# The gated output bias of the attention: a product of TensorE for each tile, or an addition of GpSimd for each batch

## The chip, the cores and the metric

One core of a Trainium2 chip runs the whole program in one launch. The metric is the time of the device in microseconds (us). Before the change it is 233.05 us, the median of three runs (232.77 to 234.43).

## The reference

One gated block of a vision-language model. Inputs are x (4 batches, 512 tokens, 128 columns), a context of 32 rows a batch, an additive side input for each of 16 heads, a mask, two scalar gates, and the weights. In short:

```
x = x + tanh(g_xattn) * (softmax(mask(q k^T / sqrt(8)) + side) v @ Wo.T + bo)    q from layernorm(x)
x = x + tanh(g_ffn)   * ffn(layernorm(x))      32 experts of width 64, four of them chosen for a token, and a shared one of 128
```

The change concerns one term of the first line: tanh(g_xattn) * bo, a row of 128 numbers that is added to every token.

## The kernel before

**Tiles and stages.** Tokens lie on the 128 partitions: 16 tiles of 128 tokens, four to a batch. The first stage is the attention, tile by tile; the second runs the feed-forward part as 17 units of 128 hidden columns for each batch of 512 tokens. Each float32 weight product of the second stage is made as three float16 products (high by high, high by low, low by high).

**Order of work.** Each of the five engines has its own list of instructions, written out by hand and worked through strictly in that order; engines meet through semaphores only. In the attention stage all of them go through the same steps (c, r), with c from -1 to 3 and r from 0 to 3, and one more, (4, 0). Each engine handles in a step several tiles at different points of their way: in step (c, r), with n for 4(c+1)+r, GpSimd prepares the bound of tile n, and TensorE makes the scores of tile n-1. For tile n-2 VectorE cuts the scores, takes the maximum and subtracts it (L1204, L1210, L1219), and ScalarE takes the exponential (L876). For tile n-3 TensorE transposes it (L558), ScalarE copies that (L867), and TensorE multiplies with the values (L598). For tile n-4 VectorE divides by the sums (L1177, L1185), TensorE transposes (L567) and ScalarE copies (L884). For tile n-5 TensorE multiplies with the output weights (L619).

**The output bank.** Bank 6 of PSUM collects a tile's new x from three products: the gated bias by a selector of 128 columns (L610: 64 rows, float16, high and low part of the bias in two row groups), the old x by the identity matrix in float32 (L611, two passes), and the attention by the gated output weights (L619). ScalarE copies the bank into the tile of x1 (L930). `out_bias` issues the first two, at the head of TensorE's step, ahead of the transposes of the tile two further on.

**The bias row.** Rows of small weights are loaded on all partitions. ScalarE scales the bias row by the gate on 64 partitions (L855), scales the output weights (L856) and copies bias and router bias to float16 (L858). VectorE subtracts that from the lower 32 rows to get the low part (L1334). VectorE also writes the selector (L1071 to L1074). The router's bias uses the same selector and the same tile of rows (L532).

**The norms.** A norm takes the four tiles of a batch: 0 to 3 are the first ones (of x), 4 to 7 the second ones (of x1). VectorE makes the moments, GpSimd makes of them the inverse deviation and the shift in four small instructions (L1482, L1483, L1485, L1489), and ScalarE normalises (L807), in two halves with other work between them, waiting for GpSimd ahead of the first half.

**GpSimd's list.** Within a step it stands in this order: the bound of a tile (L1576: mask bound plus side input, 128x512 float32), the low half of the side input (L1504) or of the keys (L1498) in the early steps, the low half of the queries (L1494), the routing of batch 0, the inverse deviation, and the low half of one unit's weights (L1520). In the second stage it makes the low half of each hidden unit (L1629).

**DMA.** All transfers are issued by SyncE. Batch 0 of x is the first of them.

Of the kernel before, what the change touches and what calls it, by code (L numbers as in the profile page):

```python
# [14 lines left out]
ALU = mybir.AluOpType  # L15
# [6 lines left out]
P = 128  # L22
# [46 lines left out]
def program(nc, x_d, att_d, rows_d, fside_d, mask_d, w1_d, w3_d, w2_d, fb_d, b2_d, cw_d, out_d):  # L69
    with ExitStack() as ctx:  # L70
# [18 lines left out]
        def a(name):  # L89
# [21 lines left out]
        ident16 = sb("ident16", [P, P], F16)  # L111
        bo_rows, bo_pick = sb("bo_rows", [2 * KEYS, DIM + EXPERTS], F16), sb("bo_pick", [2 * KEYS, P], F16)
        bound = sb("bound", [P, TILES * KEYS], F32)
# [69 lines left out]
        wo_gated, bo_gated = sem("wo_gated"), sem("bo_gated")  # L183
        pick_cleared, bo_pick_ready, bo_hi_ready, bo_ready = (
            sem("pick_cleared"), sem("bo_pick_ready"), sem("bo_hi_ready"), sem("bo_ready"))
        w_hi_ready, w_split = sem("w_hi_ready"), sem("w_split")
# [297 lines left out]
        def _(pe):  # L484
# [40 lines left out]
            def logits(n):  # L525
                pe.wait_ge(xt_hi_ready, n + 1)
                pe.wait_ge(xt_lo_ready, n + 1)
                if n == BATCHES:
                    pe.wait_ge(gw_split, 1)
                b = n - BATCHES  # L530
                if soon(n):
                    nc.tensor.matmul(product_bank(n)[:, 0:TE].rearrange("p (t e) -> p t e", t=TPB), bo_pick[:, :],  # L532
                                     bo_rows[:, DIM:DIM + EXPERTS].unsqueeze(1).to_broadcast([2 * KEYS, TPB, EXPERTS]),
                                     start=True, stop=True)
                for t in range(TPB):
                    out = cols(product_bank(n), t, EXPERTS)
                    th, tl = cols(xt_hi, b * TPB + t), cols(xt_lo, b * TPB + t)
                    nc.tensor.matmul(out, th, gw_hi[:, :], start=not soon(n), stop=False, skip_group_check=soon(n))
                    nc.tensor.matmul(out, th, gw_lo[:, :], start=False, stop=False, skip_group_check=soon(n))
                    mm = nc.tensor.matmul(out, tl, gw_hi[:, :], start=False, stop=True, skip_group_check=soon(n))  # L540
                mm.then_inc(logit_psum, 1)
# [58 lines left out]

            def out_bias(t):

                if not t.exists:
                    return
                if t.after(1):
                    pe.wait_ge(x1_ready, t.n)
                else:
                    pe.wait_ge(bo_pick_ready, 2)
                    pe.wait_ge(bo_ready, 1)
                nc.tensor.matmul(bank[6][:, 0:DIM], bo_pick[:, :], bo_rows[:, 0:DIM], start=True, stop=False)  # L610
                nc.tensor.matmul(bank[6][:, 0:DIM], ident, cols(x, t.n), start=False, stop=False)  # L611

# [58 lines left out]
            def step(c, r):  # L671
                out_bias(Tile(c, r, -3))
                prob_transposes(Tile(c, r, -1))
# [117 lines left out]
        def _(act):  # L791
# [61 lines left out]
            act.wait_ge(gates_ready, 1)  # L853
            bo_own = rows[0:2 * KEYS, ROW_BO:ROW_BO + DIM]
            nc.scalar.activation(bo_own, bo_own, ACT.Copy, scale=gates[0:2 * KEYS, 0:1]).then_inc(bo_gated, 1)  # L855
            nc.scalar.activation(a("wo"), a("wo"), ACT.Copy, scale=gates[:, 0:1]).then_inc(wo_gated, 1)  # L856
            act.wait_ge(bo_gated, 1)
            nc.scalar.activation(bo_rows[:, :], rows[0:2 * KEYS, ROW_BO:ROW_BO + DIM + EXPERTS], ACT.Copy).then_inc(bo_hi_ready, 1)  # L858
            copy_hi(1)
# [203 lines left out]
        def _(dve):  # L1063
# [6 lines left out]
            nc.vector.memset(b2_block[EXPERTS:2 * EXPERTS, :], 1.0).then_inc(b2_presets, 1)  # L1070
            nc.vector.memset(bo_pick[:, :], 0.0).then_inc(pick_cleared, 1)  # L1071
            dve.wait_ge(pick_cleared, 1)
            nc.vector.memset(bo_pick[0:1, :], 1.0).then_inc(bo_pick_ready, 1)
            nc.vector.memset(bo_pick[KEYS:KEYS + 1, :], 1.0).then_inc(bo_pick_ready, 1)  # L1074

# [226 lines left out]
            def step(c, r):  # L1302
# [27 lines left out]
                if (c, r) == (FIRST_C, 2):  # L1330
                    values_apart(0, 1)
                    split_lo(1)
                    dve.wait_ge(bo_hi_ready, 1)
                    nc.vector.tensor_tensor(bo_rows[KEYS:2 * KEYS, :], rows[KEYS:2 * KEYS, ROW_BO:ROW_BO + DIM + EXPERTS],  # L1334
                                            bo_rows[KEYS:2 * KEYS, :], ALU.subtract).then_inc(bo_ready, 1)
                if (c, r) == VALUES_AT:
# [130 lines left out]
        def _(pool):  # L1467
# [111 lines left out]
            def b2_parts():  # L1579
# [14 lines left out]
                nc.gpsimd.tensor_tensor(b2_split[:, :], b2_hi_part[:, :], b2_lo[:, :], ALU.add).then_inc(b2_ready, 1)  # L1594

            QUERY_LO_AT = {(0, 0): 1, (0, 3): 2, (1, 2): 3}
            SIDES_AT = {(-1, 0): 1, (-1, 1): 2, (-1, 2): 3}
            KEYS_AT = {(-1, 1): 1, (0, 1): 2, (1, 1): 3}

            def step(c, r):  # L1600
# [11 lines left out]

                if isinstance(c, int) and (c, r) in QUERY_LO_AT:
                    query_lo(QUERY_LO_AT[c, r])
                run_routes(ROUTE, c, r, (1, 2))
                n = norm_at(c, r, MOMENTS)
# [111 lines left out]
```

## Time and profile before

| what | value |
|---|---|
| median of three runs | 233.05 us (232.77 to 234.43) |
| the profiled execution: its own time, its span | 232.31 us, 230.5 us |
| TensorE products, busy | 214.0 us (93%), 1162 instructions |
| VectorE, busy | 180.7 us (78%), 466 instructions |
| ScalarE, busy | 154.7 us (67%), 311 instructions |
| GpSimd, busy | 158.1 us (69%), 211 instructions |
| bias products (L610) | 16, shown busy for 212 to 228 ns each |
| granted clock of TensorE | 0.998 of full speed |

The span is the time between the first and the last instruction. Busy times of TensorE are modelled and overlap, so distances between starts say more about it than durations. Times in the order of time are counted from the start of the span. An idle time in brackets is that of the engine just ahead of the instruction, with what ended it.

### The profile page before, as it was taken

How to read it: one execution, taken by the hardware profiler on the slowest of the kernel's cores; microseconds unless marked ns; L12 is line 12 of the kernel's file. 1: busy time of each engine (PE TensorE's matmuls, PEld its weight loads, DVE VectorE, ACT ScalarE, POOL GpSimd, SP SyncE). 2: the span in 40 equal slices, each digit the busy share in tenths (PEclk: the TensorE clock that was granted, in tenths of full speed). 3: DMA queues.
4: the chain of work that ended last, by engine and by line, in shares of the span. 5: the costliest groups of instructions: out<-in, count | busy, mean ns of one | idle time of the engine just before them, and what ended most of it. 6: DMA issues, size and time to landing. Idle time of an engine off the chain costs nothing.

```text
span 230.5 us, 4261 instructions
## 1 busy us (share of the span) xinstructions
PE 214.0 (93%) x1162; PEld 115.1 (50%) x1162; DVE 180.7 (78%) x466; ACT 154.7 (67%) x311; POOL 158.1 (69%) x211
## 2 busy tenths in 40 slices
PE   6589889999999988899999999999999999999983
PEld 2334566777786653444543444444454444454431
DVE  4568988978999827999895989876889876768771
ACT  2358476887776868575769676766766766666661
POOL 1768997998876509887663885767685765555661
PEclk9999999999999999999999999999999999999999
DMA  5996000000000437752066456064557063476301
GB/s 175 283 418 270 1 3 1 1 3 0 3 1 0 109 92 178 176 135 57 11 182 166 125 130 132 11 175 125 127 122 222 17 180 108 99 165 170 106 0 46
DMA packets 12361, 24.94 MB, mean 108 GB/s; under 512 B 1234, under 2 KB 2228, under 8 KB 12340
## 3 DMA queue, kind: packets, MB, share of 16 engines
q1 hardware_dynamic: 12340, 24.69, 39.3%
q8 instruction: 9, 0.15, 0.3%
q14 instruction: 12, 0.10, 0.2%
HBM read 23.38 MB, written 1.31 MB: 107 GB/s over the span
## 4 chain that ended last, share of the span: by engine, by line
PE 54%; POOL 11%; issue 5%; ACT 2%; DVE 1%; POOLq 0%; DVEq 0%
PE bank L486 15%; PE bank L488 15%; PE bank L487 15%; POOL side_lo L1629 7%; PE bank L598 2%; POOL w_lo L1520 2%; PE bank L558 1%; PE bank L611 1%; PE bank L629 1%; PE bank L731 1%; ACT prob_t L867 1%; POOL rstd L1485 0%; PE bank L619 0%; PE bank L517 0%; ACT xn L807 0%
## 5 line engine op out<-in xcount | busy, mean ns | idle before, releaser
L1629 POOL TENSOR_TENSOR side_lo<-prob_t,side_hi 128x512 f16<-128x512 f32 x67 | 77.5, 1158 | 42.0 <-ACT side_hi L996 40.4
L1364 DVE SCALAR_TENSOR_TENSOR bank<-bank,fb,score 128x512 f32<-128x512 f32 x63 | 47.6, 755 | 13.7 <-PE bank L488 12.5
L996 ACT ACTIVATE side_hi<-prob_t 128x512 f16<-128x512 f32 x67 | 42.0, 627 | 24.0 <-DVE prob_t L1373 23.7
L988 ACT ACTIVATE score<-bank,fb 128x512 f32<-128x512 f32 x68 | 46.3, 681 | 14.6 <-PE bank L488 14.1
L486 PE MATMUL bank<-xt_hi,w_hi 128*128 128x512 f16 x136 | 51.6, 380 | 0.0
L487 PE MATMUL bank<-xt_lo,w_hi 128*128 128x512 f16 x136 | 51.6, 379 | 0.0
L488 PE MATMUL bank<-xt_hi,w_lo 128*128 128x512 f16 x136 | 51.6, 379 | 0.0
L1373 DVE TENSOR_TENSOR prob_t<-bank,cw_all 128x512 f32<-128x512 f32 x63 | 43.6, 692 | 6.5
L486 PE MATMUL bank<-side_hi,w_hi 128*128 128x512 f16 (+1 forms) x69 | 26.0, 377 | 3.7 <-POOL side_lo L1629 3.5
L488 PE MATMUL bank<-side_hi,w_lo 128*128 128x512 f16 (+1 forms) x69 | 26.0, 376 | 0.0
L487 PE MATMUL bank<-side_lo,w_hi 128*128 128x512 f16 (+1 forms) x69 | 26.0, 376 | 0.0
L488 PEld LDWEIGHTS bank<-xt_hi,w_lo 128*128 128x128 f16 (+1 forms) x136 | 13.3, 98 | 16.0
L486 PEld LDWEIGHTS bank<-xt_hi,w_hi 128*128 128x128 f16 (+1 forms) x136 | 13.4, 98 | 15.6 <-ACT score L988 0.5
L1576 POOL TENSOR_TENSOR cw_all<-bound,fside 128x512 f32<-128x512 f32 x16 | 21.0, 1312 | 0.0
L1520 POOL TENSOR_TENSOR w_lo<-w_raw,w_hi 128x384 f16<-128x384 f32 x17 | 15.5, 913 | 8.0 <-ACT w_hi L894 8.0
L487 PEld LDWEIGHTS bank<-xt_lo,w_hi 128*128 128x128 f16 (+1 forms) x136 | 13.3, 98 | 15.2
L598 PEld LDWEIGHTS bank<-v_bd,prob_t 128*128 128x128 f32 x128 | 16.0, 192 | 3.7 <-ACT prob_t L867 2.4
L598 PE MATMUL bank<-v_bd,prob_t 128*128 128x36 f32 x128 | 16.3, 274 | 1.3 <-ACT prob_t L867 1.3
L807 ACT ACTIVATE xn<-x,shift,rstd 128x128 f32<-128x128 f32 x26 | 11.2, 485 | 6.0 <-POOL rstd L1485 3.8
L876 ACT ACTIVATE prob<-score 128x512 f32<-128x512 f32 x16 | 10.0, 627 | 6.4 <-DVE score L1219 6.4
L486 PEld LDWEIGHTS bank<-side_hi,w_hi 128*128 128x128 f16 (+1 forms) x69 | 6.7, 97 | 13.9 <-POOL side_lo L1629 6.5
L1204 DVE TENSOR_TENSOR bank<-bank,cw_all 128x512 f32<-128x512 f32 x16 | 11.0, 685 | 3.1 <-ACT gates L852 2.9
(165 smaller groups left out, 359.1 us busy)
## 6 DMA issues: line engine op xcount, KB each, us to landing
cw_all<-cw_scratch SPq DMA_DIRECT2D x24, 512.0 KB, 5.8
cw_all<-cw_scratch SPq DMA_DIRECT2D x8, 384.0 KB, 5.3
w_raw<-w_in SPq DMA_DIRECT2D x3, 960.0 KB, 10.3
x<-x_in SPq DMA_DIRECT2D x4, 256.0 KB, 7.9
cw_all<-cw_scratch SPq DMA_DIRECT2D x8, 128.0 KB, 2.8
fside<-fside_in SPq DMA_DIRECT2D x1, 768.0 KB, 9.0
y_out<-x SPq DMA_DIRECT2D x3, 256.0 KB, 6.7
att<-att_in SPq DMA_DIRECT2D x1, 512.0 KB, 5.0
```

The lines of the kernel that those rows point to most:

```text
L486: nc.tensor.matmul(out, w_h, m_h, start=start, stop=False)
L487: nc.tensor.matmul(out, w_h, m_l, start=False, stop=False)
L488: return nc.tensor.matmul(out, w_l, m_h, start=False, stop=stop)
L598: mm = nc.tensor.matmul(cols(bank[3 + t.par], ch, VCOLS), prob_t[:, t.par, ch, :], v, start=True, stop=True)
L807: ins = nc.scalar.activation(cols(xn, t), cols(src, b * TPB + t), ACT.Identity, bias=cols(shift, i, 1), scale=cols(rstd, i, 1))
L988: nc.scalar.activation(silu[:, par, :], bank[2 * par][:, :], ACT.Silu, bias=cols(fb, FB_B1 + j, 1)).then_inc(silu_ready, 1)
L996: nc.scalar.activation(h_hi[:, (b + r) % HBUFS, :], h_v[:, (b + r) % 2, :], ACT.Copy).then_inc(h_hi_ready, 1)
L1364: nc.vector.scalar_tensor_tensor(h_u[:, :], h_u[:, :], cols(fb, FB_B3 + j, 1), silu[:, par, :], ALU.add, ALU.mult).then_inc(u_ready, 1)
L1373: nc.vector.tensor_tensor(h_v[:, par, :], h_u[:, :], cwj, ALU.mult).then_inc(v_ready, 1)
L1520: nc.gpsimd.tensor_tensor(unit_weights(w_lo, j), unit_weights(w_raw, j), unit_weights(w_hi, j), ALU.subtract)\
L1576: nc.gpsimd.tensor_tensor(heads(tile_bound(t)), over_heads(cols(bound, t.n, KEYS)), heads(cols(fside, t.place, HK)), ALU.add).then_inc(bou ...
L1629: nc.gpsimd.tensor_tensor(h_lo[:, at, :], h_v[:, (b + r) % 2, :], h_hi[:, at, :], ALU.subtract)\
```

## The change

The bias product of each tile (L610) is left out. In its place GpSimd adds the gated bias row to a whole batch of x (four tiles, 128x512 float32) and writes the sum to x1, once for each of the four batches; the residual's product reads x1 where it read x. The additions stand in GpSimd's list at the steps (-1, 2), (0, 0), (1, 0) and (1, 3), behind the low half of the queries and ahead of the routing and the inverse deviation. TensorE waits for the addition of a batch ahead of its first tile. ScalarE now scales the bias row on all 128 partitions. The float16 rows keep the router's bias alone: ScalarE's copy and VectorE's low part have 32 columns where they had 160, the copy no longer waits for the scaled bias, and TensorE's waits for them move from tile 0's bias product to the first router product.

```diff
-        bo_rows, bo_pick = sb("bo_rows", [2 * KEYS, DIM + EXPERTS], F16), sb("bo_pick", [2 * KEYS, P], F16)
+        gb_rows, gb_pick = sb("gb_rows", [2 * KEYS, EXPERTS], F16), sb("gb_pick", [2 * KEYS, P], F16)
...
                 if n == BATCHES:
                     pe.wait_ge(gw_split, 1)
+                    pe.wait_ge(gb_pick_ready, 2)
+                    pe.wait_ge(gb_ready, 1)
...
-            def out_bias(t):
+            def residual_source(t):
 
                 if not t.exists:
                     return
                 if t.after(1):
                     pe.wait_ge(x1_ready, t.n)
-                else:
-                    pe.wait_ge(bo_pick_ready, 2)
-                    pe.wait_ge(bo_ready, 1)
-                nc.tensor.matmul(bank[6][:, 0:DIM], bo_pick[:, :], bo_rows[:, 0:DIM], start=True, stop=False)
-                nc.tensor.matmul(bank[6][:, 0:DIM], ident, cols(x, t.n), start=False, stop=False)
+                if t.place == 0:
+                    pe.wait_ge(x_biased, t.batch + 1)
+                nc.tensor.matmul(bank[6][:, 0:DIM], ident, cols(x1, t.n), start=True, stop=False)
...
-            bo_own = rows[0:2 * KEYS, ROW_BO:ROW_BO + DIM]
-            nc.scalar.activation(bo_own, bo_own, ACT.Copy, scale=gates[0:2 * KEYS, 0:1]).then_inc(bo_gated, 1)
+            bo_own = rows[:, ROW_BO:ROW_BO + DIM]
+            nc.scalar.activation(bo_own, bo_own, ACT.Copy, scale=gates[:, 0:1]).then_inc(bo_gated, 1)
             nc.scalar.activation(a("wo"), a("wo"), ACT.Copy, scale=gates[:, 0:1]).then_inc(wo_gated, 1)
-            act.wait_ge(bo_gated, 1)
-            nc.scalar.activation(bo_rows[:, :], rows[0:2 * KEYS, ROW_BO:ROW_BO + DIM + EXPERTS], ACT.Copy).then_inc(bo_hi_ready, 1)
+            nc.scalar.activation(gb_rows[:, :], rows[0:2 * KEYS, ROW_GB:ROW_GB + EXPERTS], ACT.Copy).then_inc(gb_hi_ready, 1)
...
+            def input_biased(b):
+
+                by_tile = lambda t: cols(t, b, SEQ).rearrange("p (t d) -> p t d", t=TPB)
+                pool.wait_ge(bo_gated, 1)
+                pool.wait_ge(x_loaded[b], 16)
+                nc.gpsimd.tensor_tensor(by_tile(x1), by_tile(x),
+                                        rows[:, ROW_BO:ROW_BO + DIM].unsqueeze(1).to_broadcast([P, TPB, DIM]), ALU.add)\
+                    .then_inc(x_biased, 1)
+
+            BIASED_AT = {(-1, 2): 0, (0, 0): 1, (1, 0): 2, (1, 3): 3}
...
                 if isinstance(c, int) and (c, r) in QUERY_LO_AT:
                     query_lo(QUERY_LO_AT[c, r])
+                if (c, r) in BIASED_AT:
+                    input_biased(BIASED_AT[c, r])
                 run_routes(ROUTE, c, r, (1, 2))
                 n = norm_at(c, r, MOMENTS)
```

## Rows read from the trace of the kernel before

**Rows 1.** Busy time (instructions) by stretch; at the end clock, DMA share, GB/s.
```profile
38.00:53.30 15.30, 15.11 (x103) 11.02 (x102) 13.23 (x32) 13.56 (x34) 14.98 (x19) 1.00 0.01 2
...
127.00:222.00 95.00, 94.89 (x449) 44.12 (x450) 77.11 (x167) 65.03 (x107) 63.06 (x77) 1.00 0.48 122
```

**Rows 2.** TensorE in order of time, tile 1: start, duration (us), instruction, [idle before].
```profile
33.41 0.31 PE L567 MATMUL bank<-att,o_n 128*128 128x128 f32 x1
33.65 0.23 PE L610 MATMUL bank<-bo_rows,bo_pick 64*128 64x128 f16 x1
33.80 0.49 PE L611 MATMUL bank<-x,att 128*128 128x128 f32 x2
34.13 0.60 PE L558 MATMUL bank<-att,prob 128*128 128x128 f32 x4
```

**Rows 3.** GpSimd's bounds, from the view of one line: ns shortest/median/longest.
```profile
L1576 POOL TENSOR_TENSOR cw_all<-bound,fside x16: 1251/1262/1729, 15.7 to 70.7; 128x512 f32<-128x512 f32 x16
```

**Rows 4.** GpSimd in order of time, from the fourth bound to norm 2's shift.
```profile
24.98 1.61 POOL L1576 TENSOR_TENSOR cw_all<-bound,fside 128x512 f32<-128x512 f32 x1
26.55 0.65 POOL L1482 TENSOR_TENSOR var_eps<-moments,eps 128x4 f32<-128x4 f32 x1
...
28.46 0.20 POOL L1489 TENSOR_TENSOR shift<-neg_mean,rstd 128x4 f32<-128x4 f32 x1
28.61 1.26 POOL L1576 TENSOR_TENSOR cw_all<-bound,fside 128x512 f32<-128x512 f32 x1
```

**Rows 5.** ScalarE and TensorE in order of time, around tile 2's exponential.
```profile
28.74 0.88 ACT L807 ACTIVATE xn<-x,shift,rstd 128x128 f32<-128x128 f32 x2 [1.62 <-POOL rstd L1485]
28.82 0.49 PE L611 MATMUL bank<-x,att 128*128 128x128 f32 x2
30.27 0.66 PE L558 MATMUL bank<-att,prob 128*128 128x128 f32 x4 [0.97 <-ACT prob L876]
```

**Rows 6.** VectorE in order of time: key products, the bias row's split, a cut.
```profile
8.92 0.68 DVE L1114 TENSOR_TENSOR kbd_hi<-k_hi,att 128x512 f16<-128x512 f16 x1
...
21.21 0.56 DVE L1334 TENSOR_TENSOR bo_rows<-rows,bo_rows 32x160 f16<-32x160 f32 x1
...
25.38 1.76 DVE L1114 TENSOR_TENSOR kbd_hi<-k_hi,att 128x512 f16<-128x512 f16 x1
...
32.36 0.70 DVE L1204 TENSOR_TENSOR bank<-bank,cw_all 128x512 f32<-128x512 f32 x1
```

**Rows 7.** GpSimd in order of time, norms 3 to 5 and its idle times.
```profile
37.92 0.20 POOL L1482 TENSOR_TENSOR var_eps<-moments,eps 128x4 f32<-128x4 f32 x1 [1.16 <-DVE moments L1092]
...
46.76 0.20 POOL L1489 TENSOR_TENSOR shift<-neg_mean,rstd 128x4 f32<-128x4 f32 x1
...
54.16 0.91 POOL L1520 TENSOR_TENSOR w_lo<-w_raw,w_hi 128x384 f16<-128x384 f32 x1 [0.89 <-ACT w_hi L894]
...
61.05 0.20 POOL L1482 TENSOR_TENSOR var_eps<-moments,eps 128x4 f32<-128x4 f32 x1 [0.81 <-DVE moments L1092]
...
62.52 0.20 POOL L1489 TENSOR_TENSOR shift<-neg_mean,rstd 128x4 f32<-128x4 f32 x1
```

**Rows 8.** ScalarE and TensorE in order of time, at norms 4 and 5.
```profile
47.48 0.87 ACT L807 ACTIVATE xn<-x,shift,rstd 128x128 f32<-128x128 f32 x2
49.32 0.28 ACT L884 ACTIVATE o_t<-bank 128x128 f32<-128x128 f32 x1 [0.45 <-PE bank L567]
52.13 1.08 PE L598 MATMUL bank<-v_bd,prob_t 128*128 128x36 f32 x8
63.15 0.87 ACT L807 ACTIVATE xn<-x,shift,rstd 128x128 f32<-128x128 f32 x2
```

**Rows 9.** Waits of TensorE and ScalarE in the third part of the attention stage.
```profile
61.40 0.66 PE L558 MATMUL bank<-att,prob 128*128 128x128 f32 x4 [0.27 <-ACT prob L876]
71.86 0.63 ACT L876 ACTIVATE prob<-score 128x512 f32<-128x512 f32 x1 [1.61 <-DVE score L1219]
```

**Rows 10.** GpSimd in order of time, at the end of the attention stage.
```profile
86.18 1.79 POOL L1520 TENSOR_TENSOR w_lo<-w_raw,w_hi 128x384 f16<-128x384 f32 x2 [6.87 <-ACT w_hi L894]
```

More of the change, by code:

```diff
@@ L183, in program @@
         wo_gated, bo_gated = sem("wo_gated"), sem("bo_gated")
-        pick_cleared, bo_pick_ready, bo_hi_ready, bo_ready = (
-            sem("pick_cleared"), sem("bo_pick_ready"), sem("bo_hi_ready"), sem("bo_ready"))
+        pick_cleared, gb_pick_ready, gb_hi_ready, gb_ready = (
+            sem("pick_cleared"), sem("gb_pick_ready"), sem("gb_hi_ready"), sem("gb_ready"))
+        x_biased = sem("x_biased")
         w_hi_ready, w_split = sem("w_hi_ready"), sem("w_split")
@@ L529, in logits @@
                     pe.wait_ge(gw_split, 1)
+                    pe.wait_ge(gb_pick_ready, 2)
+                    pe.wait_ge(gb_ready, 1)
                 b = n - BATCHES
                 if soon(n):
-                    nc.tensor.matmul(product_bank(n)[:, 0:TE].rearrange("p (t e) -> p t e", t=TPB), bo_pick[:, :],
-                                     bo_rows[:, DIM:DIM + EXPERTS].unsqueeze(1).to_broadcast([2 * KEYS, TPB, EXPERTS]),
+                    nc.tensor.matmul(product_bank(n)[:, 0:TE].rearrange("p (t e) -> p t e", t=TPB), gb_pick[:, :],
+                                     gb_rows[:, :].unsqueeze(1).to_broadcast([2 * KEYS, TPB, EXPERTS]),
                                      start=True, stop=True)
@@ L671, in step @@
             def step(c, r):
-                out_bias(Tile(c, r, -3))
+                residual_source(Tile(c, r, -3))
                 prob_transposes(Tile(c, r, -1))
@@ L1070, in _ @@
             nc.vector.memset(b2_block[EXPERTS:2 * EXPERTS, :], 1.0).then_inc(b2_presets, 1)
-            nc.vector.memset(bo_pick[:, :], 0.0).then_inc(pick_cleared, 1)
+            nc.vector.memset(gb_pick[:, :], 0.0).then_inc(pick_cleared, 1)
             dve.wait_ge(pick_cleared, 1)
-            nc.vector.memset(bo_pick[0:1, :], 1.0).then_inc(bo_pick_ready, 1)
-            nc.vector.memset(bo_pick[KEYS:KEYS + 1, :], 1.0).then_inc(bo_pick_ready, 1)
+            nc.vector.memset(gb_pick[0:1, :], 1.0).then_inc(gb_pick_ready, 1)
+            nc.vector.memset(gb_pick[KEYS:KEYS + 1, :], 1.0).then_inc(gb_pick_ready, 1)
             def input_stats(n):
@@ L1332, in step @@
                     split_lo(1)
-                    dve.wait_ge(bo_hi_ready, 1)
-                    nc.vector.tensor_tensor(bo_rows[KEYS:2 * KEYS, :], rows[KEYS:2 * KEYS, ROW_BO:ROW_BO + DIM + EXPERTS],
-                                            bo_rows[KEYS:2 * KEYS, :], ALU.subtract).then_inc(bo_ready, 1)
+                    dve.wait_ge(gb_hi_ready, 1)
+                    nc.vector.tensor_tensor(gb_rows[KEYS:2 * KEYS, :], rows[KEYS:2 * KEYS, ROW_GB:ROW_GB + EXPERTS],
+                                            gb_rows[KEYS:2 * KEYS, :], ALU.subtract).then_inc(gb_ready, 1)
                 if (c, r) == VALUES_AT:
```

## The prediction

> **What bounds the kernel now.** I read the stretches first, then the engines' instructions in order of time from 18 to 87 us, and the chain of waits last. Between 38 and 53 us, the middle of the attention stage, TensorE is busy for 15.11 of 15.30 us and GpSimd for 14.98, so the engine that is to be relieved and the one that is to be loaded are both full [rows 1]. From 127 to 222 us TensorE alone sets the pace (94.89 of 95), and nothing the change touches runs there. So the change acts in the attention stage, and whatever delay or lead that stage has at its end is handed on: GpSimd stands idle for 6.87 us before 86.18 us, waiting for a ScalarE copy [rows 10], and everything behind follows from there. The chain of waits can be followed back only to 59 us, so for the earlier part I go by who waited for whom in the order of time.
>
> **What TensorE saves.** Of a tile's output work, the bias product starts 0.24 us behind the transpose, and the residual's product 0.15 us behind the bias product: 33.41, 33.65, 33.80, and the next transposes at 34.13 [rows 2]. The slot that goes is thus 0.15 us a tile. It could be nothing, if the weight load that now stands open before the bias product then stands open before the residual's, and at most the 0.23 us for which the product is shown busy. I take 0.15, the distance between starts on an engine that runs without a break here. The page TensorE: Matmul & The Clock Gate of the Trainium skill, section Back-to-back issue gap, gives about 81 ns for a sustained product of 128 columns. By that price five tiles would bring 0.4 us as an estimate, and the whole sum would come out some 0.35 higher; the trace does not agree, and the row decides, as it is this very product.
>
> Sixteen tiles are not sixteen savings. A slot counts only where TensorE ran on without a break from it to something that another engine was waiting for. Going through the tiles in order, that holds for tiles 1, 4, 6, 12 and 13. At tile 0 TensorE then waits 0.97 us for ScalarE's exponentials [rows 5]; at tile 8 it waits for them at 61.40 us [rows 9], at tiles 2 and 3 more briefly. At tiles 5 and 7 the transpose ahead of the bias product had already released ScalarE. At 9 to 11 VectorE paces: ScalarE waits 1.61 us for its scores at 71.86 us [rows 9]. At 14 and 15 the chain has left TensorE for GpSimd [rows 10]. Five times 0.15 is 0.75 us; below each stands at its place in the order of time, as the delays that it meets decide what it is worth.
>
> **What GpSimd gains in work.** Four additions of 128x512 float32. The nearest row is its addition of the mask bound to the side input, the same shape and types with one broadcast operand: 1.25 to 1.73 us, median 1.26 [rows 3]; following instructions start 1.22 us later when nothing interferes. I take 1.25 a piece, 5.0 in all; the longest, 1.73, stays as the upper bound. GpSimd works strictly in its written order, so each addition delays what is queued behind it: the bounds of later scores (VectorE's cut), the low halves of queries (TensorE's scores), and the inverse deviations, which ScalarE's normalisation waits for. Bounds have room: the tightest of those behind an addition, tile 4's, starts at 28.61 and takes 1.26, 2.5 us ahead of VectorE's cut at 32.36 [rows 4, 6]. The query half behind it waits with the same delay as TensorE's scores of its tile. The deviations have no such room.
>
> *First addition (after the third bound).* Behind it stand the fourth bound and norm 2's deviation, whose shift ended at 28.66 us [rows 4]. ScalarE waited 1.62 us for just that, with its exponential of tile 2 and then TensorE (0.97 us idle) behind it [rows 5]. There is no slack. Here GpSimd also meets VectorE's key product: that took 0.68 us at 8.92 us and 1.76 at 25.38, where it ended 0.6 us after the bound's slot; and GpSimd's small addition behind the bound was stretched to 0.65 [rows 4, 6]. Read as mere slowing down, the new addition would take over some 0.45 us of stretch and shift the deviation by only 0.8. Read as one running after the other, the 0.6 us is paid once, wherever it falls, and the shift is the whole 1.25. The key product's end fits the second, and I take 1.25. The page SBUF — State Buffer, section Who interferes with whom, of the Trainium skill states an exclusive lock for a VectorE instruction with two SBUF inputs against a GpSimd one that reads SBUF. By it the term is 1.25, by plain sharing 0.8, and the whole sum 0.45 less. VectorE's own saving (the split of the bias row, 0.56 us at 21.21 us [rows 6], of which most was the wait for GpSimd) reaches nothing, as the deviation is later.
>
> *Second and third additions.* Norm 3's deviation had 1.16 us of idle time before it [rows 7]: with two additions it starts 1.3 us late, and ScalarE is busy with other work until it is there. The third addition stands right in front of norm 4's deviation and makes that 2.55 us late: the shift ends at 46.96 + 2.55 = 49.5 us [rows 7]. ScalarE wanted it at 47.48 us [rows 8], by then delayed by 1.25 less tiles 1 and 4, so at 48.4: it waits 1.1 us. Of this 0.45 is taken up by its own idle time before 49.32, and the rest, 0.55 us with the gap before it, goes to TensorE at 52.13 us [rows 8].
>
> *Fourth addition.* GpSimd regains 0.89 us at 54.16 and 0.81 at 61.05 [rows 7], so norm 5's shift ends about 2.1 us late, at 64.8, against ScalarE's need at 63.15 + 1.35 = 64.5 [rows 8]. The 0.3 us goes into the stretch that VectorE paces, and I count it at nothing; if that cover is gone it costs 0.3.
>
> **Small parts.** The shorter copy of the gate's bias on ScalarE saves about 0.1 us ahead of an idle time: nothing. Scaling the bias row on 128 partitions in place of 64 keeps its number of columns: nothing. TensorE's four waits for the biased input come over 2 us after the additions' ends (the first starts behind the bound's place at 24.98 and ends near 26.5, tile 0's residual product starts at 28.82 [rows 4, 5]; the later ones have three steps of lead): nothing, at most 0.1 each as an estimate, below any idle gap quoted here. The two waits moved to the router's product are fulfilled by the split at 21.21 us, before any second norm exists. No DMA and no instruction of SyncE's queue is added or moved; GpSimd issues none.
>
> **Sum.** +1.25 − 0.15 − 0.15 + 0.55 − 0.15 − 0.15 − 0.15 = +1.05, say +1.0 us. The profiled execution took 232.31 us, with a span of 230.5 and 1.8 outside it; it would take 233.3. The median shown is 233.05, 0.74 above it, and I add the sum to the median: 234.0 us.
>
> **The rivals.**
> - *GpSimd's lag stays hidden* (chance 0.17): only the five tiles count, −0.75, 232.3 us. For it: GpSimd has idle time, 2.9 us by [rows 7]. Against it: the 1.62 us for which ScalarE already waits at 28.74.
> - *TensorE bounds every tile* (0.05): 15 × 0.15 = −2.3, 230.8 us, which also needs the former. Against it are the idle times of [rows 5, 9].
> - *GpSimd becomes the pacemaker* (0.15), the one that ends clearly slower: if an addition takes as long as the longest bound, 1.73, the 0.48 more comes once at norm 2, about 1.4 in all by norm 4 and 1.9 by norm 5, where ScalarE now waits each time. The norms 4 and 5 then come some 3.9 and 3.9 us late, and the end some 3.2 late: 236.2 us. The point from which it decides is an addition of about 1.5 us, where the loss passes 2.3. For it: the bound at 24.98, next to VectorE's two-input work, took 1.61 [rows 4]; against it: the second and third addition lie where VectorE has no such work.
> - *The first term is 0.8 and not 1.25* (0.08): 0.45 less, 233.6 us.
> - The change leaves the products out as plainly as it adds the additions; that it does not do so is no case here. The forecast with its own spread, 233.3 to 235.2, has the rest, 0.55.
>
> A difference of 1%, 2.3 us, is about what a measurement of this kernel can tell from no change. Faster by more needs all fifteen tiles: 0.05. Slower by more needs the pacemaker or both ends of the forecast's terms: 0.15. Within: 0.80. The range runs from a little below the hidden case, 231.9, to just short of the pacemaker's price, 236.0, as that price falls with every tenth the addition is shorter.
>
> **What would show it.** Right: the new addition at 1.2 to 1.3 us; ScalarE's wait before norm 2 up from 1.62 to nearly 2.9 us and TensorE's wait before tile 2's transposes at 30.27 us (now 0.97) up by as much; a new wait of about 1 us before norm 4's normalisation; the residual's product 0.15 us nearer to the next transposes; GpSimd's wait before 86 us about the same, ending 1 us later. Wrong: no new ScalarE wait near 48 us (then the hidden case), additions above 1.5 us (then the pacemaker), or the transpose-to-residual distance unchanged at 0.39 us, which would take the whole saving away and put the time near 234.8.

## The result and the profile after

The changed kernel takes 234.94 us, the median of 13 runs (233.40 to 236.88), against 233.67 us for the kernel before beside it (13 runs, 232.58 to 234.70). The ratio is 1.0063, with a 95% interval of 1.0036 to 1.0090: a little slower, by about 1.3 to 1.5 us.

The runs of both kernels lie in groups, and the mean granted clock of TensorE tells them apart. Beside the experiments the kernel before ran 92 times: 59 runs at a clock of 0.998 or more took about 232.6 us, 33 runs at 0.985 to 0.992 took about 234.5 us. Of the 13 runs of the changed kernel only two had a clock of 1.000, and they took 233.40 and 233.43 us; the other eleven, at 0.978 to 0.993, took 234.4 to 236.9 us. So there are two questions: what the change costs at full clock (about 0.8 us by these runs, where the sum said 1.05), and why the clock now falls nearly every time.

The page of the changed kernel: its profiled execution took 236.88 us, the longest of the 13. TensorE has its 16 instructions less, GpSimd its four more.

```profile
span 234.9 us, 4240 instructions
...
PE 215.9 (92%) x1146; PEld 117.6 (50%) x1146; DVE 179.5 (76%) x466; ACT 155.0 (66%) x311; POOL 162.7 (69%) x215
...
PEclk9999965999999999999999999999999999999999
```

TensorE is yet busy for longer (215.9 us, 214.0 before). The last line says why: in two of the 40 slices the clock is at 6 and 5 tenths. The stretches around them, busy time (instructions) of TensorE's products, its weight loads, VectorE, ScalarE and GpSimd, then clock, DMA share, GB/s:

```profile
24.00:28.00 4.00, 3.55 (x23) 2.23 (x21) 3.97 (x12) 2.32 (x4) 4.00 (x4) 1.00 0.02 6
28.00:32.00 4.00, 1.49 (x11) 1.22 (x11) 3.88 (x9) 1.30 (x3) 3.86 (x7) 0.87 0.00 0
32.00:36.00 4.00, 3.85 (x13) 2.46 (x14) 1.12 (x3) 1.91 (x7) 4.00 (x4) 0.50 0.00 0
36.00:41.00 5.00, 5.00 (x24) 4.38 (x23) 2.35 (x6) 2.76 (x7) 3.69 (x9) 0.50 0.00 0
41.00:44.00 3.00, 3.00 (x23) 2.25 (x21) 2.93 (x14) 1.15 (x3) 1.09 (x4) 0.96 0.00 0
```

From 28 to 32 us TensorE works for 1.49 us only; from 32 to 41 us its clock is at 0.50, the level of 1.2 GHz, and it works without a pause. What happened ahead of it, in order of time (start, duration, instruction, [idle before]), GpSimd, ScalarE and TensorE:

```profile
16.37 0.20 POOL L1489 TENSOR_TENSOR shift<-neg_mean,rstd 128x4 f32<-128x4 f32 x1
...
25.75 1.59 POOL L1601 TENSOR_TENSOR x<-x,rows 128x512 f32<-128x512 f32 x1
27.29 1.71 POOL L1576 TENSOR_TENSOR cw_all<-bound,fside 128x512 f32<-128x512 f32 x1
...
30.42 0.20 POOL L1489 TENSOR_TENSOR shift<-neg_mean,rstd 128x4 f32<-128x4 f32 x1
30.70 0.88 ACT L808 ACTIVATE xn<-x,shift,rstd 128x128 f32<-128x128 f32 x2 [2.86 <-POOL rstd L1485]
32.15 1.11 PE L561 MATMUL bank<-att,prob 128*128 128x128 f32 x4 [2.51 <-ACT prob L876]
...
33.49 0.63 PE L585 MATMUL bank<-side_hi,ident 128*128 128x512 f16 x1
...
90.50 1.79 POOL L1520 TENSOR_TENSOR w_lo<-w_raw,w_hi 128x384 f16<-128x384 f32 x2 [6.52 <-ACT w_hi L894]
```

The first addition (L1601) and the bound behind it delay norm 2's shift. ScalarE waits for it for 2.86 us, where [rows 5] show 1.62, and TensorE for 2.51 us ahead of tile 2's transposes, where they show 0.97. The first products behind that wait are already slow: 0.63 us, and the next one starts 0.42 us later (33.91 us), where products of this size start 0.22 us apart at full clock (26.66 and 26.88 in the same trace).

### The profile page after: what moved, and what is told of

It reads as the page before. It is cut to its first block, busy times and chain, and to the rows that moved or that the text cites. A ratio compares the mean times of both kernels' runs of the same rounds, so it can differ in the third digit from the quotient of the medians.

```text
span 234.9 us, 4240 instructions
## 1 busy us (share of the span) xinstructions
PE 215.9 (92%) x1146; PEld 117.6 (50%) x1146; DVE 179.5 (76%) x466; ACT 155.0 (66%) x311; POOL 162.7 (69%) x215
## 4 chain that ended last, share of the span: by engine, by line
PE 48%; POOL 11%; issue 6%; DVE 5%; ACT 2%; POOLq 0%; DVEq 0%
PE bank L487 15%; PE bank L489 14%; PE bank L488 14%; POOL side_lo L1641 7%; POOL w_lo L1520 2%; PE bank L601 1%; DVE smax L1210 1%; DVE bank L1204 1%; PE bank L630 1%; DVE score L1219 1%; PE bank L561 1%; PE bank L732 1%; ACT prob_t L867 1%; POOL rstd L1485 0%; DVE top L1278 0%
## 5 line engine op out<-in xcount | busy, mean ns | idle before, releaser
L601 PEld LDWEIGHTS bank<-v_bd,prob_t 128*128 128x128 f32 x128 | 16.8, 200 | 4.4 <-ACT prob_t L867 3.1
L601 PE MATMUL bank<-v_bd,prob_t 128*128 128x36 f32 x128 | 17.2, 282 | 1.7 <-ACT prob_t L867 1.5
L561 PE MATMUL bank<-att,prob 128*128 128x128 f32 x64 | 11.1, 300 | 4.7 <-ACT prob L876 4.6
```

What stands on the lines that cost most here:

```text
L561: tr = nc.tensor.transpose(cols(bank[2], ch), cols(prob[:, t.par, :], ch), ident)
L601: mm = nc.tensor.matmul(cols(bank[3 + t.par], ch, VCOLS), prob_t[:, t.par, ch, :], v, start=True, stop=True)
```

## The experiments

All were timed in five rounds, with the kernel before beside them (medians 232.91, 232.83 and 232.71 us in the three groups). Two theories stood at the start. **A**: the sum of the prediction holds about as it is, and the rest of the loss is the clock, which falls because TensorE's wait ahead of tile 2's transposes has grown. **B**: the additions cost more on the path than the sum says, and the clock is a bystander.

### The clock alone

*Spare products in TensorE's wait, changed kernel.* Ten products of a tile of zeros into a bank not in use, ahead of tile 2's transposes.

```diff
                 residual_source(Tile(c, r, -3))
+                if (c, r) == (0, 1):
+                    keep_warm(10, bank[2])
                 prob_transposes(Tile(c, r, -1))
```

> The changed kernel with ten spare products of zeros (128x512, float16, into a bank that is free then) put on TensorE behind tile 0's residual product, where it idles 2.51 us before tile 2's transposes. Theory A: the first addition makes that idle time long enough for TensorE's clock to fall, and most of the loss beyond 1 us is the half-speed stretch behind it. Then the granted clock is 1.00 in the stretch behind the wait, ScalarE's wait for norm 2's shift stays near 2.9 us, and the time is near the fastest runs of the changed kernel, about 233.4 us in every run, 0.0 to +0.3% to before. Rival B: the clock falls for another reason, or its fall costs nothing beside waits that are there anyway. Then the median stays at +0.5% or more, with mean clocks of 0.98 to 0.99 in some runs.

Measured: 233.21 us (12 runs, 233.03 to 234.04), ratio 1.0009 [0.9983, 1.0035]. The stretches of its profile (columns as above), and then its order of time:

```profile
28.00:32.00 4.00, 3.48 (x21) 1.95 (x20) 3.76 (x8) 2.13 (x7) 3.86 (x7) 1.00 0.01 4
32.00:36.00 4.00, 3.96 (x29) 2.96 (x29) 2.25 (x5) 2.65 (x8) 4.00 (x5) 1.00 0.00 0
```

```profile
15.51 0.20 POOL L1491 TENSOR_TENSOR shift<-neg_mean,rstd 128x4 f32<-128x4 f32 x1
28.63 2.32 PE L495 MATMUL bank<-zeros 128*128 128x512 f16 x10
29.58 0.20 POOL L1491 TENSOR_TENSOR shift<-neg_mean,rstd 128x4 f32<-128x4 f32 x1
29.87 0.88 ACT L810 ACTIVATE xn<-x,shift,rstd 128x128 f32<-128x128 f32 x2 [2.88 <-POOL rstd L1487]
31.32 0.66 PE L561 MATMUL bank<-att,prob 128*128 128x128 f32 x4 [0.37 <-ACT prob L878]
...
34.54 0.31 PE L570 MATMUL bank<-att,o_n 128*128 128x128 f32 x1
34.69 0.39 PE L612 MATMUL bank<-x,att 128*128 128x128 f32 x2
35.10 0.65 PE L561 MATMUL bank<-att,prob 128*128 128x128 f32 x4
...
49.51 0.88 ACT L810 ACTIVATE xn<-x,shift,rstd 128x128 f32<-128x128 f32 x2 [0.99 <-POOL rstd L1487]
53.61 1.08 PE L601 MATMUL bank<-v_bd,prob_t 128*128 128x36 f32 x8 [0.26 <-ACT prob_t L869]
62.53 0.66 PE L561 MATMUL bank<-att,prob 128*128 128x128 f32 x4 [0.75 <-ACT prob L878]
86.72 1.80 POOL L1522 TENSOR_TENSOR w_lo<-w_raw,w_hi 128x384 f16<-128x384 f32 x2 [6.52 <-ACT w_hi L896]
```

ScalarE still waits 2.88 us and the transposes still stand behind its exponential; only the idle time of TensorE is filled, and 1.7 us of the median goes (234.94 to 233.21). That is theory A. Against the profile without the spare products: norm 1's shift starts 0.86 us earlier here (15.51, 16.37), tile 2's transposes start 0.83 us earlier (31.32, 32.15), and GpSimd's wait near 86 us ends 3.78 us earlier (86.72, 90.50). Between the last two marks 2.95 us were lost in that run, and the stretch at 0.50 is what lies between them.

The 0.86 us at the start are TensorE as well. Eight of its early products, first in the profile without spare products in the wait, then in the one with them:

```profile
7.32 1.91 PE L504 MATMUL bank<-att 128*128 128x128 f32 x8
...
7.01 1.06 PE L504 MATMUL bank<-att 128*128 128x128 f32 x8
```

They take 1.91 us in place of 1.06, as the products behind the wait take 1.11 (32.15) in place of 0.66 (31.32). The granted clock reads 1.00 there in this profile; in that of the version with the keys moved, further down, it reads 0.50 from 8.0 to 10.5 us, over the last of these products and the next ones. Three of the thirteen traces have this slow start. It lies ahead of all that the change and the spare products touch, and how many of the other runs have it is not known.

*Spare products in the kernel before*, four at the same place.

> The kernel before with four spare products of zeros on TensorE where it idles 0.97 us before tile 2's transposes. The runs of the kernel before lie in two groups, 232.3 to 233.0 us at a mean clock of 0.998 to 1.000 and 234.2 to 234.7 at 0.985 to 0.992. Theory A: the second group is the same fall of TensorE's clock in the same wait, so the change did not bring the fall, it made it common. Then all runs lie in the first group. Rival B: the second group comes from elsewhere (the start, another wait). Then about a third of the runs still lie near 234.5.

Measured: 232.61 us (12 runs, 232.37 to 233.26), ratio 0.9953 [0.9924, 0.9981].

```profile
29.41 1.03 PE L494 MATMUL bank<-zeros 128*128 128x512 f16 x4
30.60 0.66 PE L558 MATMUL bank<-att,prob 128*128 128x128 f32 x4 [0.15 <-ACT prob L878]
```

Of the 35 runs of the kernel before beside it, 14 took 234.3 us or more; here none of 12 did. The second group of the kernel before is thus the same fall of the clock at the same wait, which is 0.97 us there (in a run at full clock; none of the second group was traced). The spare products themselves cost nothing: the runs of the kernel before at full clock beside it took 232.60. So the version above gives the price of the change at full clock: 233.21 less 232.70, the kernel before at full clock beside it, 0.5 us by the medians, and 0.7 by the quickest runs (233.03, 232.30).

### The parts at full clock

*Products left out, no additions, five spare products.* The output lacks the gated bias here, as it does in the other run without additions below.

```diff
-                if t.place == 0:
-                    pe.wait_ge(x_biased, t.batch + 1)
-                nc.tensor.matmul(bank[6][:, 0:DIM], ident, cols(x1, t.n), start=True, stop=False)
+                nc.tensor.matmul(bank[6][:, 0:DIM], ident, cols(x, t.n), start=True, stop=False)
...
-                if (c, r) in BIASED_AT:
-                    input_biased(BIASED_AT[c, r])
```

> The kernel without bias products and without additions (its output lacks the gated bias), with five spare products in TensorE's wait there (1.38 us). It gives the saving of TensorE alone at full clock: 231.2 to 231.6 us in all runs, 1.0 to 1.3 us below the kernel before with spare products (232.4 to 232.7). The sum on record said 0.75 us, so 231.7 to 231.9; the rival that every tile counts, at the 0.35 us that a tile's group is now shorter, said 5 us, near 227.5.

Measured: 231.52 us (12 runs, 231.10 to 232.12), 1.0 us under the kernel before at full clock beside it (232.56, as for the next version and the last). TensorE and GpSimd in order of time:

```profile
38.33 0.66 PE L561 MATMUL bank<-att,prob 128*128 128x128 f32 x4 [0.41 <-ACT prob L876]
52.09 1.08 PE L601 MATMUL bank<-v_bd,prob_t 128*128 128x36 f32 x8 [0.43 <-ACT prob_t L867]
85.19 1.80 POOL L1520 TENSOR_TENSOR w_lo<-w_raw,w_hi 128x384 f16<-128x384 f32 x2 [6.52 <-ACT w_hi L894]
```

GpSimd's wait ends 0.99 us before that of [rows 10]. Norm 1's shift, ahead of the first bias product, starts 0.25 us later here than in the kernel before (15.77, 15.52); counted from it the lead is 1.24 us, and by the quickest runs (231.10, 232.30) it is 1.2. Sixteen products bring 1.0 to 1.2 us and no more, as TensorE now waits for ScalarE at places where it had run on.

*Additions alone, bias products kept, nine spare products.*

```diff
                 if t.after(1):
                     pe.wait_ge(x1_ready, t.n)
...
+                if t.place == 0:
+                    pe.wait_ge(x_biased, t.batch + 1)
                 nc.tensor.matmul(bank[6][:, 0:DIM], bo_pick[:, :], bo_rows[:, 0:DIM], start=True, stop=False)
...
+                if (c, r) in BIASED_AT:
+                    input_biased(BIASED_AT[c, r])
```

> The kernel before with its bias products and the four additions at the changed kernel's places, with nine spare products in TensorE's wait there (2.16 us). It gives the additions' cost at full clock: the sum on record said 1.25 + 0.55 = 1.8 us above 232.5, near 234.3. If the clock was most of the loss of the additions, it is under 1 us, near 233.2.

Measured: 234.39 us (11 runs, 234.06 to 234.98), 1.8 us above the 232.56. Its marks, TensorE, ScalarE and GpSimd:

```profile
31.42 0.66 PE L559 MATMUL bank<-att,prob 128*128 128x128 f32 x4 [0.21 <-ACT prob L881]
49.55 0.88 ACT L812 ACTIVATE xn<-x,shift,rstd 128x128 f32<-128x128 f32 x2 [0.70 <-POOL rstd L1490]
87.71 1.79 POOL L1525 TENSOR_TENSOR w_lo<-w_raw,w_hi 128x384 f16<-128x384 f32 x2 [6.88 <-ACT w_hi L899]
```

Against [rows 5] tile 2's transposes come 1.15 us late; against [rows 10] the end of the stage comes 1.53 us late. Of the 0.38 between, 0.1 is there at tile 2's products with the values (33.84 us, 32.59 in the kernel before), and the rest joins where norm 4 makes ScalarE wait 0.70 us. Of the remaining 0.3 us, 0.2 lies outside the span: that part of the time is 2.0 us in the runs with additions (234.1 less 232.1) and 1.8 in those without; why is open.

*The third addition moved into an idle time*, to step (1, 2), with ten spare products.

```diff
-            BIASED_AT = {(-1, 2): 0, (0, 0): 1, (1, 0): 2, (1, 3): 3}
+            BIASED_AT = {(-1, 2): 0, (0, 0): 1, (1, 2): 2, (1, 3): 3}
```

> The changed kernel with the ten spare products, and the third addition moved behind norm 4's deviation, into the 0.89 us for which GpSimd idles behind the low half of the queries of batch 3. Against the same kernel without the move (233.2 us) this prices the third addition's place. The sum on record says 0.55 us: 232.6 to 232.7, and ScalarE's wait at norm 4 (0.99 us there) gone. Rival: ScalarE's wait there was covered by TensorE's work, and the time stays at 233.1 to 233.2.

Measured: 233.05 us (12 runs, 232.78 to 233.58), 0.16 us under the version with spare products alone, where the expectation had the whole second term; the kernel before at full clock beside it is 0.1 lower, too (232.60, 232.70). ScalarE's wait at norm 4 is gone, and at tile 8's transposes TensorE is 0.58 us ahead of the version with spare products alone: 54.59 against 54.89 (shown further down), with norm 1's shift 0.28 later (15.79, 15.51). Then, at norm 5, ScalarE and TensorE:

```profile
64.78 0.88 ACT L810 ACTIVATE xn<-x,shift,rstd 128x128 f32<-128x128 f32 x2 [0.70 <-POOL rstd L1487]
66.23 0.66 PE L561 MATMUL bank<-att,prob 128*128 128x128 f32 x4 [0.88 <-ACT prob L878]
```

Norm 5's shift stands behind the same four additions and comes no earlier than without the move (64.50, 64.29). ScalarE now waits 0.70 us for it, where it had 0.18, and tile 11's transposes start at 66.23 us, 66.03 without the move: only 0.08 of the 0.58 is left. So the third addition's delay is real at norm 4 and has the forecast size, but moved this way most of it comes back at norm 5.

### With the clock left to itself

*First addition alone moved*: the gating stands ahead of ScalarE's normalisation of batch 1, and the addition behind the first bound.

```diff
-            normalise(1, ALL).then_inc(xn_ready, 1)
-            sides_hi(1)
             act.wait_ge(rows_loaded, 16)
...
+            normalise(1, ALL).then_inc(xn_ready, 1)
+            sides_hi(1)
             copy_hi(1)
...
-            BIASED_AT = {(-1, 2): 0, (0, 0): 1, (1, 0): 2, (1, 3): 3}
+            BIASED_AT = {(0, 0): 1, (1, 0): 2, (1, 3): 3}
...
                 bound_side(Tile(c, r, 2))
+                if (c, r) == (FIRST_C, 0):
+                    input_biased(0)
```

> The changed kernel with the first addition alone moved: ScalarE gates the bias ahead of its normalisation of batch 1, where it idles 2.15 us, and GpSimd adds batch 0 right behind its first bound, where it idles 1.12 us waiting for ScalarE. Theory A: the loss comes from the addition's place ahead of norm 2's deviation. Then ScalarE's wait there is back near 1.6 us, TensorE's before tile 2's transposes under 1 us, the clock stays at 1.00, and the time is 232.5 to 233.0, at or a little below before (five tiles' 0.75 us less the third addition's 0.55). Rival B: the loss follows GpSimd's total work, wherever the additions stand. Then it stays at +0.5% or so.

Measured: 233.29 us (12 runs, 232.08 to 234.09), ratio 0.9991 [0.9958, 1.0024]. At full clock it is 232.08 to 232.37, 1.0 to 1.3 us under the changed kernel at full clock, as the first term says. The wait, however, hardly shortened (2.27 us for TensorE, 2.51 before the move). Norm 2's shift is back where the kernel before has it, 12.96 us behind norm 1's (12.94 there), but TensorE and ScalarE came to the wait earlier, too. *Additions alone*, without spare products (edit as above):

> The kernel before, with its bias products, and the four additions at their places in the changed kernel (their sums are overwritten by the copy of the output bank). This prices the additions without what TensorE saves. By the sum on record they cost 1.25 + 0.55 = 1.8 us; theory A adds the half-speed stretch in the runs in which the clock falls, so 235 to 237 us. Rival: the additions cost under 0.5 us, and the loss is on TensorE's side (a heavier weight load at the head of the tile's group). Then under 233.6 us.

Measured: 235.79 us (6 runs, 234.49 to 237.08), ratio 1.0118 [1.0073, 1.0163]; the one run at a clock of 0.998 took 234.49. The wait ahead of tile 2's transposes in the order of time and the stretch behind it (columns as above), first of the version with the first addition moved:

```profile
30.56 0.66 PE L561 MATMUL bank<-att,prob 128*128 128x128 f32 x4 [2.27 <-ACT prob L876]
```

```profile
32.00:36.00 4.00, 3.97 (x30) 3.00 (x28) 2.56 (x6) 2.65 (x9) 4.00 (x4) 1.00 0.00 0
```

Then of the additions alone:

```profile
31.77 0.66 PE L559 MATMUL bank<-att,prob 128*128 128x128 f32 x4 [2.16 <-ACT prob L879]
```

```profile
32.00:36.00 4.00, 3.99 (x18) 2.51 (x17) 1.31 (x3) 1.57 (x5) 4.00 (x5) 0.57 0.01 4
```

Nearly the same wait, 2.27 and 2.16 us, and in one run the clock stays, in the other it falls. The wait makes the fall possible; it does not settle it in each run.

*Products left out, no additions*, without spare products:

> The changed kernel without the additions and the waits for them: the residual is taken from x, and the output lacks the gated bias. This prices what TensorE saves. By the sum on record five tiles count, 0.75 us in all: 232.0 to 232.4 against 232.7 (its fast cluster). Rival: every tile counts, 2.3 us, near 230.5. Other rival: nothing counts, as the weight load that stood open before the bias product now stands open before the residual's.

Measured: 233.03 us (12 runs, 231.23 to 233.47), ratio 0.9976 [0.9944, 1.0008]; four runs at 231.2 to 231.6, eight at 232.6 or more, with a clock of 0.993. A quicker TensorE waits longer: 1.38 us ahead of tile 2's transposes in place of 0.97, and in the profiled run the clock is 0.68 from 32 to 36 us. So leaving out the products seems to raise the share of runs in which the clock falls, too (eight of 12 here, 33 of 92 for the kernel before), though 12 runs leave room for chance.

*All four additions in GpSimd's idle times*: the first as above, the others at (0, 2), (1, 2) and (3, 0).

```diff
-            BIASED_AT = {(-1, 2): 0, (0, 0): 1, (1, 0): 2, (1, 3): 3}
+            BIASED_AT = {(0, 2): 1, (1, 2): 2, (3, 0): 3}
```

> The changed kernel with all four additions where GpSimd idles: batch 0 behind the first bound (the bias gated early, as in the run before with the first addition early), batch 1 ahead of norm 3's deviation, batch 2 behind batch 3's low queries, batch 3 ahead of norm 6's deviation. Theory A (place, not amount): at full clock as fast as the kernel without the additions, 231.2 to 231.6 us; but TensorE's wait before tile 2's transposes was 2.27 us with the first addition early, so the clock still falls in many runs and those lie at 232.5 to 233.5. Rival B (amount): GpSimd's 5 us more cost at least 1 us at full clock, 232.5 or more there.

Measured: 232.98 us (12 runs, 231.41 to 235.65), ratio 0.9972 [0.9936, 1.0008]. The four quickest runs took 231.41 to 231.62, the same as with no additions at all (231.2 to 231.6): it is the place of the additions that costs, not their amount. The other eight took 232.8 or more; TensorE's wait is 2.26 us in the profiled run.

*The same, with GpSimd's low keys of batch 1 moved behind norm 2's deviation*, so that the deviation comes earlier.

```diff
-            KEYS_AT = {(-1, 1): 1, (0, 1): 2, (1, 1): 3}
+            KEYS_AT = {(0, 1): 2, (1, 1): 3}
...
                     inverse_deviation(n)
+                if (c, r) == (FIRST_C, 3):
+                    keys_lo_apart(1)
```

> As the run with all additions placed, and GpSimd's low half of batch 1's keys moved from ahead of the fourth tile's bound to behind norm 2's deviation. Nothing needs it before batch 1's scores, and 1.04 us of GpSimd's work thereby leaves the way to norm 2's shift. Theory A: ScalarE's wait for that shift falls from 2.7 to about 1.7 us, TensorE's from 2.27 to about 1.3 us, most runs keep the full clock, and the time is 230.3 to 231.3, faster than before by about 1.5 us (0.6%). Rival: another wait (the score's VectorE chain, or the low queries that end 1 us later) takes its place, and the time stays at 231.2 or more at full clock.

Measured: 232.61 us (12 runs, 231.38 to 235.57); the four quickest took 231.38 to 231.57, no gain over the version before, and four took 235.1 us or more, at clocks of 0.974 to 0.985. The forecast missed; ScalarE, TensorE and then the stretch show where the gain went:

```profile
28.52 0.88 ACT L808 ACTIVATE xn<-x,shift,rstd 128x128 f32<-128x128 f32 x2 [1.68 <-POOL shift L1489]
30.05 0.66 PE L561 MATMUL bank<-att,prob 128*128 128x128 f32 x4 [1.37 <-ACT prob L876]
31.89 0.58 PE L585 MATMUL bank<-side_hi,ident 128*128 128x512 f16 x1 [0.96 <-POOL q_lo L1494]
```

```profile
32.00:36.00 4.00, 4.00 (x20) 2.62 (x18) 0.92 (x4) 1.02 (x3) 3.56 (x5) 0.66 0.00 0
```

Both waits shortened as expected, 2.7 to 1.68 and 2.26 to 1.37, but the low queries stay where they were, since GpSimd has the same work ahead of them as before. TensorE, which comes earlier, waits 0.96 us for them at the scores right behind, and the clock still falls (0.66).

### A version that beats both

*All four additions placed, and nine spare products in the wait.*

> All four additions placed in GpSimd's idle times, as in the earlier run, and nine spare products of zeros in TensorE's wait (2.26 us there) before tile 2's transposes. Theory A: place and clock are the whole loss. Then every run lies where the placed kernel lay at full clock, 231.4 to 231.7 us, 0.5% or more below the median of the kernel before. Rival: the spare products delay the transposes or the clock falls elsewhere as well, and runs above 232.3 us remain.

Measured: 232.03 us (12 runs, 231.35 to 232.33), ratio 0.9959 [0.9936, 0.9982]: 0.4% under the kernel before, and 1.2 us under the changed kernel with spare products (233.21). Its best run equals the best of the version without spare products (231.35, 231.41); nine of the 12 are 0.5 to 1.0 us above, and what that is stays open.

## Why the prediction was right or wrong

The forecast was 234.0 us with a range of 231.9 to 236.0. The median of 234.94 lies in it and within 1% of the kernel before. Its make-up is another than the one worked out: two errors of opposite sign are in it, so that the number came this near is in part luck.

**The step that is missing: the clock.** The prediction has TensorE's wait ahead of tile 2's transposes grow, and charges its length. It read [rows 1], where the clock is 1.00 from 38 us on, and said nothing on what TensorE does behind a longer wait. The runs show that: with the wait at 2.51 us the clock falls to 0.50 behind it, which cost 2.95 us in the profiled execution; filling the wait with spare products takes 1.7 us off the median and leaves the wait's cause as it was. The kernel before does the same in 33 of 92 runs, and by its time one of the three runs shown was such a one (234.43 us). So the median of 233.05 to which the sum was added was already 0.4 us above the 232.6 us of a run at full clock. The Trainium skill's page TensorE: Matmul & The Clock Gate, section HAM oscillation — how this bites in real kernels, tells of the clock falling to the lower level when TensorE runs in bursts between waits; the stretches at 0.50 and 0.57 agree with it in kind, and the run at 1.00 behind 2.27 us shows that it does not do so every time here.

**First addition, +1.25.** Right in kind and in size. With the additions alone norm 2's shift starts at 29.69 us, 1.23 later than in [rows 4], and TensorE's lag is 1.25 at tile 2's products with the values (33.84, 32.59). In the changed kernel with spare products the shift is 1.12 late (29.58), ScalarE waits 2.88 us ("nearly 2.9" was forecast), and tile 2's transposes come 1.05 us later than in [rows 5]. Of the two readings of VectorE's meeting with GpSimd, 0.8 and 1.25, the second is the nearer: the stretch is paid once. The addition (1.59 us) and the bound behind it (1.71) now run long, and the small instruction behind them is back at 0.20, where [rows 4] show 0.65. The exclusive lock of the Trainium skill's page SBUF — State Buffer, section Who interferes with whom, would give the full 1.25; the trace, with 1.12 and 1.23, agrees with it more nearly than with plain sharing.

**Five tiles at 0.15, −0.75.** The five places were right, the size was not: the measured saving is 1.0 us by the medians and 1.24 in the trace without additions, counted from norm 1's shift. Counted so, TensorE's lead over the kernel before settles at 0.18 us behind tile 1's product, 0.30 behind tile 4's, 0.65 behind tile 6's, 0.90 behind tile 12's and 1.25 behind tile 13's, and what it gains between is lost again at its next wait. The prediction took the one distance from the bias product to the residual's. Where TensorE runs on, three distances change. Weight loads (PEld) and, for the second, products of tile 6, first in the kernel before with spare products, then in the changed one with them:

```profile
53.27 0.22 PEld L567 LDWEIGHTS bank<-att,o_n 128*128 128x128 f32 x1
53.61 0.09 PEld L610 LDWEIGHTS bank<-bo_rows,bo_pick 64*128 64x128 f16 x1
53.77 0.30 PEld L611 LDWEIGHTS bank<-x,att 128*128 128x128 f32 x2
```

```profile
54.42 0.22 PEld L570 LDWEIGHTS bank<-att,o_n 128*128 128x128 f32 x1
54.53 0.34 PEld L612 LDWEIGHTS bank<-x,att 128*128 128x128 f32 x2
...
54.53 0.31 PE L570 MATMUL bank<-att,o_n 128*128 128x128 f32 x1
54.67 0.39 PE L612 MATMUL bank<-x,att 128*128 128x128 f32 x2
54.89 0.60 PE L561 MATMUL bank<-att,prob 128*128 128x128 f32 x4
```

And the weight load of the transposes behind tile 1, in the changed kernel with spare products:

```profile
35.10 0.42 PEld L561 LDWEIGHTS bank<-att,prob 128*128 128x128 f32 x4 [0.21 <-ACT prob L878]
```

The load for the bias product came 0.34 us behind the load ahead of it (53.61, 53.27); the load for the residual's now comes 0.11 behind (54.53, 54.42), beside the transpose's product. From the transpose to the next transposes it is 0.36 us (54.53, 54.89), where [rows 2] show 0.72 for the same sequence. Thus 0.36 us at tile 6. At tile 1 it is 0.56 (34.54, 35.10), a saving of 0.16, since the next transposes' load there waits 0.21 us for ScalarE: the forecast size, for another reason. The prediction's bounds, nothing and 0.23, both look at the product alone, and 0.36 lies above them. By the 81 ns that the Trainium skill's page TensorE: Matmul & The Clock Gate, section Back-to-back issue gap, gives for a product, five tiles would be 0.4 us as an estimate; the measurement is more than twice that, and it decides.

**Third addition, +0.55.** It does what was said: ScalarE waits 0.99 us (1.1 forecast) for a shift that ends at 49.4 (49.5 forecast), and moving the addition away makes TensorE 0.58 us earlier at tile 8's transposes. With the bias products kept it is about half of that, 0.27 us. What the prediction did not say is that norm 5 takes most of it back when the third addition is moved next to the fourth.

**Second and fourth addition, 0.** Where they stand no lasting delay is seen: the lag is 1.13 us at [rows 9]'s transposes (62.53 against 61.40) and 1.12 at tile 13's (73.67 against 72.55). The fourth does cost when ScalarE comes to norm 5 earlier, as the version with the third addition moved shows.

**The sum.** At full clock GpSimd's last wait ends 71.21 us behind norm 1's shift with additions (86.72 less 15.51), 69.42 without additions and products (85.19 less 15.77), and 70.66 in the kernel before (86.18 less 15.52). So the additions cost 1.79 us on top of the shortened tiles, where 1.25 and 0.55 were forecast, and the products bring 1.24, where 0.75 was forecast. Together it is +0.55 in these traces and 0.5 to 0.7 by the times, where the forecast was +1.05: the miss is the size of the tiles' saving. The parts are not independent, as the additions alone cost 1.53 of span where the bias products are kept. The clock then added some 1.5 us to the median (234.94 against 233.4).

**The rivals.** *TensorE bounds every tile* falls with the waits for ScalarE at 38.33 and 52.09. *The lag stays hidden* falls with ScalarE's waits of 2.88 and 0.99. *GpSimd becomes the pacemaker*: two of the four additions are above its point of 1.5 us (1.59 here; the fourth takes 1.72 at 61.61 us), but all four together cost 1.79, and its price was 3.9 at norms 4 and 5; the changed kernel's runs above 235 us come to its time by the clock.

## What to carry to other kernels

Before a wait of TensorE is lengthened, or work is taken from TensorE just ahead of one, look at the granted clock in the stretches behind that wait, and at the clock and time of several runs: two groups of times with two clocks say that the clock already falls in part of the runs. Price a product that goes by the distance between the work ahead of it and the work behind it, weight loads included, and not by its own slot. An addition on another engine costs by its place in that engine's list: the same four cost 1.8 us where they stood and nothing measurable in idle times.

## What the runs showed of the hardware

- TensorE's clock went to 0.50 after a wait of 2.51 us in a stretch otherwise full, and stayed there from 32 to 41 us while TensorE worked without a pause; after 2.16 us it was 0.57 over the next 4 us, and after 2.27 us it stayed at 1.00 in another run. The kernel before lost about 1.9 us in 33 of 92 runs, and in none of 12 with spare products in a wait that is 0.97 us in its trace. What decides it from run to run is open.
- Products of zeros into an unused bank cost nothing measurable in that wait (232.61 us against 232.60 at full clock without them) and kept the clock at 0.989 or more in the kernel before.
- A float16 product on 64 rows between float32 ones on 128 had its weight load 0.34 us behind the load ahead of it (at tile 6), against 0.11 for the float32 load that took its place.
- GpSimd's addition of 128x512 float32 took 1.26 to 1.29 us at some places and 1.59 to 1.72 at others; beside the long ones VectorE's key product runs (1.76 us at 26.12 and 0.80 at 61.41 in the changed kernel; 0.68 at its shortest in [rows 6]).
